# Attention over half of the queries at a time, all keys first, with the score maxima of each half carried by itself

## The chip, the cores and the metric

The kernel runs on one core of a Trainium2 chip. The number that counts is the device time of one launch in microseconds (us). Three runs of the kernel before gave 1272.42, 1275.05 and 1275.88 us, median 1275.05.

## What is computed

One transformer block in float32 on x of shape 8 x 512 x 128 (8 batches, 512 tokens, 128 features). Around it lie a layer norm with per-batch scale and shift, and gated residuals.

```python
q, k, v = proj(Wq), proj(Wk), proj(Wv)            # 16 heads of 8 dimensions
scores = q.k + q.rel_emb[clip(i - j, -128, 128)]  # content and relative position
attn = softmax(scores / sqrt(8));  local = attn @ v
sigma = elu(q) + 1
global_ = (sigma @ M) / (sigma @ z + 1e-6)        # linear attention
out = (gate * local + (1 - gate) * global_) @ Wo.T + bo
x = x + ga * out
x = x + gb * moe(layernorm(x) * (1 + cb) + sb)    # 32 experts, top 8, and a shared one
```

## The kernel before

The kernel is written by hand, one instruction stream for each engine, with semaphores between them; nothing is reordered by a planner. The order in the source is the order on the engine. The eight batches go through two alternating stages.

**attend(b)**, the attention of batch b. TensorE makes 64 score tiles of 128 keys by 32 queries and 16 heads (128 x 512 numbers) in three PSUM banks in turn (`full_scores`, line 1095 for the content part, line 1102 for the relative part). ScalarE takes the exponential of each (line 556). After eight tiles, a unit, TensorE multiplies the unit's probabilities with the values in four quarters, one behind every second tile (`values`, line 1118). A tile is "near" when its queries lie within one block of 128 from its keys: it then needs 16 relative products beside its 8 content products. A "far" tile has the relative part folded into its keys and needs only the 8. 40 tiles of 64 are near, 24 are far. Tile n may only start when the exponential of tile n-3 is done.

Between the tiles the next batch is prepared, at fixed tile numbers: `TURN_H`=18 turns the normed input, `MM_Q`=21 and `MM_K`=26 project queries and keys, `MM_V`=34 the values, `MM_LIN0`=42 and `MM_LIN1`=48 do the linear attention, `TURN_C`=52 turns the expert weights. Each TensorE step is followed by one of ScalarE (`bias_q`, `bias_k`, `copy_lead`, `exp_negative`) behind the exponential of the same tile (`exp_negative` behind that of tile 37), and by a chain on VectorE (`prepare`): q is cut into three bfloat16 pieces (lines 743 to 746), then k, then k with the far term added (line 763), then the values get their bias (line 769), and sigma is finished (line 773). Linear half 0 on TensorE waits for sigma. Meanwhile GpSimd builds two operands from the pieces, `content_op` (line 448) after the q pieces and `rel_op` (line 458) after a small table that SyncE's queue stores and loads again behind the k pieces (lines 329 and 337).

**after_attend(b)**, 18 slots. It turns and combines the heads, does the output projection and the second norm of batch b, runs the experts of batch b-1 (one block of gate, up, spread and down products per slot), and makes the score maxima of batch b+1: in slots 1 to 16 two `lead_scores` of all keys against a group of 16 queries (lines 1063 and 1074), reduced by VectorE (line 800). Batch 0 has no experts to run there. After slot 16 one transpose (line 1083) turns all maxima, VectorE negates them (line 805), and the queue stores them to memory (line 380) and loads them as one row of the query operand `qst` (line 386). Ahead of that the same queue has sent the 36 loads of keys and queries for batch b+1 (line 355), which start when attend(b) is over. attend(b+1) begins with a wait for those loads and for the maxima.

Of the kernel before, what the change touches and what calls it, by code (L numbers as in the profile page):

```python
# [63 lines left out]
NL = S // QL  # L64
TAIL_BANK, OUT_BANK = 6, 4
UNIT = 8
NU = KB * NG // UNIT
# [5 lines left out]

PREP_LINKS, OUT_LINKS, ROUTE_LINKS = 18, 5, 21


# [5 lines left out]
def build(nc, a, out):  # L82
    ctx = ExitStack()
    with ctx:
# [53 lines left out]
        rel_op = sb("rel_op", [P, S // HD, HP, HD], BF16)  # L138
        col_max = sb("col_max", [P, 2, NL], BF16)
        max_rows = sb("max_rows", [2 * NL, P], BF16)  # L140

# [138 lines left out]
        N_STACK = 2 * (len(PIECES) + 4 * len(RUNS))  # L280
        N_MAX = 2
        N_OPS = 4
# [14 lines left out]
        if LEAD_AT[-1] != NL:  # L297
            raise ValueError(f"NL is {LEAD_AT[-1]}")
        TURN_AT = len(LEADS)
        FIRST_BLOCK = 0  # L300
# [9 lines left out]
        def _(sp):  # L310
# [62 lines left out]

            def load_maxima(b):

                sp.wait_ge(max_in, ONE + 32 * b)
                sp.nop(nofuse=True)
                sp.wait_ge(max_rows_done, b + 1)
                for s in range(2):
                    sp.dma_start(max_dram[s].rearrange("a (u x) -> u a x", x=QL),  # L380
                                 max_rows[NL * s:NL * (s + 1), :].rearrange("u (a x) -> u a x", a=HP)
                                 ).then_inc(max_stored, 16)
                sp.wait_ge(max_stored, ONE + 32 * (b + 1))
                sp.nop(nofuse=True)
                for s in range(2):
                    sp.dma_start(qst[SLOT * s + MROW:SLOT * s + MROW + 1, s], max_dram[s:s + 1]).then_inc(max_in, 16)

# [125 lines left out]
        def _(act):  # L513
# [34 lines left out]
            def attend(b, prepare_next):  # L548
                for n in range(KB * NG):
                    kb, g, u = n // NG, n % NG, n // UNIT  # L550
# [99 lines left out]
        def _(dve):  # L650
# [144 lines left out]
            def lead_maxima(b, u):  # L795
                if u == 0:
                    dve.wait_ge(col_max_turned, ONE + b)
                dve.wait_ge(scores_a, ONE + NL * b + u + 1)
                pair = 2 * (u % NPAIR)
                dve.tensor_reduce(col_max[:, :, u], ps[:, pair:pair + 2, :], AX_X, ALU.max).then_inc(group_maxima, 1)  # L800

            def negate_maxima(b):
                dve.wait_ge(max_stored, ONE + 32 * b)
                dve.wait_ge(col_max_turned, ONE + b + 1)
                dve.tensor_scalar(max_rows[:].rearrange("r (a c i) -> r c a i", a=HP, c=2),
                                  bank[0].bitcast(BF16)[0:2 * NL, 0:P].rearrange("r (c a i) -> r c a i", a=HP, c=2),
                                  -1.0, None, ALU.mult).then_inc(max_rows_done, 1)
# [101 lines left out]
            def after_attend(b, feed, maxima_next):  # L909
# [71 lines left out]
            hand_over(0)  # L981
            for u in range(NL):
                lead_maxima(0, u)
            negate_maxima(0)
            prepare(1)
# [13 lines left out]
        def _(pe):  # L999
# [14 lines left out]
            def turn_h(b):  # L1014
                pe.wait_ge(h_done, ONE + b + 1)
                turn(lambda n: cut(bank[3], n), lambda n: x_pre[:, n, :], ident[:]).then_inc(h_turned, 1)

# [61 lines left out]

            def turn_col_max(b):  # L1080
                pe.wait_ge(group_maxima, NL * (b + 1))
                pe.nop(nofuse=True)
                pe.transpose(bank[0].bitcast(BF16)[0:2 * NL, 0:P], col_max[:].rearrange("p s u -> p (s u)"),
                             identb[:]).then_inc(col_max_turned, 1)
# [47 lines left out]
            def attend(b, prepare_next, fed=None):  # L1132
                pe.wait_ge(stacks_in, ONE + 16 * N_STACK * (b + 1))
                pe.nop(nofuse=True)
                pe.wait_ge(max_in, ONE + 16 * N_MAX * (b + 1))
                for n in range(KB * NG):
                    full_scores(b, n)
                    if n >= UNIT and n % UNIT in VALUES:
# [64 lines left out]
            def after_attend(b, feed, maxima_next):  # L1203
# [52 lines left out]
                for k in range(SLOTS):  # L1256
# [46 lines left out]
            pe.wait_ge(rel_lead_ready, 1)  # L1303
            for u in range(NL):
                lead_scores(0, [u])
            turn_col_max(0)
            pe.wait_ge(consts_ready, 4)
# [77 lines left out]
```

## Time and profile before

| | |
|---|---|
| median of three runs | 1275.05 us |
| the profiled execution | 1271.63 us |
| its span, first to last instruction | 1269.9 us |
| TensorE busy | 1119.7 us, 88% |
| VectorE busy | 701.5 us, 55% |
| ScalarE busy | 558.8 us, 44% |
| GpSimd busy | 337.0 us, 27% |
| mean granted TensorE clock | 0.964 |

The span is made of about nine periods: a start-up of 109 us, then one attend and one after_attend for each batch, together some 142 us (attend of batch 2 starts at 384.26 us, that of batch 3 at 525.91 us). A share of busy time is an average over stages of different kinds. What matters at a given place is which engine is waited for there. TensorE's busy time counts pipelined products whose ends are modelled, so distances between starts tell more than durations.

### The profile page before, as it was taken

How to read it: one execution, taken by the hardware profiler on the slowest of the kernel's cores; microseconds unless marked ns; L12 is line 12 of the kernel's file. 1: busy time of each engine (PE TensorE's matmuls, PEld its weight loads, DVE VectorE, ACT ScalarE, POOL GpSimd, SP SyncE). 2: the span in 40 equal slices, each digit the busy share in tenths (PEclk: the TensorE clock that was granted, in tenths of full speed). 3: DMA queues.
4: the chain of work that ended last, by engine and by line, in shares of the span. 5: the costliest groups of instructions: out<-in, count | busy, mean ns of one | idle time of the engine just before them, and what ended most of it. 6: DMA issues, size and time to landing. Idle time of an engine off the chain costs nothing. (4 is left out here: it accounts for less than half of the span.)

```text
span 1269.9 us, 34044 instructions
## 1 busy us (share of the span) xinstructions
PE 1119.7 (88%) x14724; PEld 654.9 (52%) x14724; DVE 701.5 (55%) x1311; ACT 558.8 (44%) x916; POOL 337.0 (27%) x233
## 2 busy tenths in 40 slices
PE   3286966698999989898999999898999999998898
PEld 1124742375446744575447744575447644575454
DVE  7892546653774377653775376653765377503432
ACT  2103620365426633465327633565327633564443
POOL 3600500051322423151322323151323232002333
PEclk9999995699999999999999999999999999999899
DMA  8610221021200231022201131022100131000000
GB/s 161 195 72 29 74 57 65 22 73 42 73 21 22 73 84 50 19 74 44 72 20 37 56 88 46 20 73 52 68 26 27 63 87 42 11 3 10 1 9 9
DMA packets 52021, 65.71 MB, mean 52 GB/s; under 512 B 17392, under 2 KB 46960, under 8 KB 47344
## 3 DMA queue, kind: packets, MB, share of 16 engines
q1 hardware_dynamic: 51872, 63.52, 17.7%
q8 instruction: 118, 1.93, 0.6%
q14 instruction: 31, 0.25, 0.1%
HBM read 44.50 MB, written 19.01 MB: 50 GB/s over the span
## 5 line engine op out<-in xcount | busy, mean ns | idle before, releaser
L556 ACT ACTIVATE probs<-ps 128x512 f32<-128x512 f32 x512 | 293.1, 598 | 189.8 <-PE ps L1102 161.9
L800 DVE TENSOR_REDUCE col_max<-ps 128x2 bf16<-128x1024 f32 x256 | 302.5, 1227 | 121.4 <-PE ps L1074 120.8
L471 POOL TENSOR_TENSOR probs<-probs,spread 128x512 f32<-128x512 f32 x128 | 163.6, 1278 | 538.0 <-DVE probs L815 496.2
L1102 PE MATMUL ps<-qrel,rel 128*128 128x32 bf16 x5120 | 210.4, 194 | 0.0
L574 ACT ACTIVATE probs<-ps 128x512 f32<-128x512 f32 x136 | 81.4, 599 | 247.2 <-PE ps L1164 247.1
L1102 PEld LDWEIGHTS ps<-qrel,rel 128*128 128x128 bf16 x5120 | 181.3, 102 | 0.0
L1118 PE MATMUL ps<-probs,v_ones 128*32 128x256 f32 x2048 | 158.6, 390 | 2.7 <-ACT probs L556 1.7
L1095 PE MATMUL ps<-qst,kst 128*128 128x64 bf16 x2560 | 134.9, 198 | 27.3 <-DMA qst<-max_rows_by_slot 25.5
L1197 PE MATMUL ps<-probs,wd 128*128 128x512 f32 x272 | 150.2, 640 | 0.0
L1095 PEld LDWEIGHTS ps<-qst,kst 128*128 128x128 bf16 x2560 | 102.5, 101 | 87.9 <-issue 50.8
L1063 PE MATMUL ps<-k_pc,content_op 64*128 64x512 bf16 x512 | 96.2, 428 | 37.8 <-DVE col_max L800 27.6
L815 DVE TENSOR_TENSOR probs<-ps,probs 128x512 f32<-128x512 f32 x136 | 93.0, 684 | 60.7 <-PE ps L1164 54.0
L580 ACT COPY spread<-ps 128x512 f32<-128x512 f32 x128 | 75.1, 587 | 71.8 <-PE ps L1185 71.8
L1074 PE MATMUL ps<-rel_lead,rel_op 64*64 64x512 bf16 x1024 | 96.2, 442 | 0.0
L956 DVE COPY probs<-ps 128x512 f32<-128x512 f32 x16 | 10.3, 686 | 143.0 <-PE ps L1118 143.0
L1063 PEld LDWEIGHTS ps<-k_pc,content_op 64*128 64x128 bf16 x512 | 20.7, 95 | 125.2 <-issue 124.7
L1162 PE MATMUL ps<-h_hi,wg_lo 128*128 128x512 f32 x136 | 75.0, 551 | 0.9 <-issue 0.9
L1095 PEld LDWEIGHTS ps<-qst,kst_far 128*128 128x128 bf16 x1536 | 53.2, 98 | 38.0 <-ACT probs L556 28.2
L458 POOL TENSOR_TENSOR rel_op<-lead,ownb 128x1024 bf16<-128x1024 bf16 x32 | 62.9, 1995 | 28.7 <-DMA lead<-q_lead_rows 28.7
L1095 PE MATMUL ps<-qst,kst_far 128*128 128x64 bf16 x1536 | 66.0, 194 | 0.6
L448 POOL TENSOR_TENSOR content_op<-q_pc,ownb 128x1024 bf16<-128x1024 bf16 x32 | 66.3, 2101 | 0.0
L1162 PE MATMUL ps<-h_hi,wu_lo 128*128 128x512 f32 x136 | 54.4, 400 | 8.0 <-DVE probs L815 8.0
(163 smaller groups left out, 1202.7 us busy)
## 6 DMA issues: line engine op xcount, KB each, us to landing
qst<-q_pieces SPq DMA_DIRECT2D x96, 64.0 KB
qrel<-q_pieces SPq DMA_DIRECT2D x32, 192.0 KB
qrel<-q_pieces SPq DMA_DIRECT2D x32, 128.0 KB
q_pieces<-q_pc SPq DMA_DIRECT2D x8, 384.0 KB, 3.0
k_pieces<-k_pc SPq DMA_DIRECT2D x8, 384.0 KB, 2.8
q_pieces<-q_even SPq DMA_DIRECT2D x8, 384.0 KB, 3.5
q_pieces<-q_odd SPq DMA_DIRECT2D x8, 384.0 KB, 4.4
k_pieces<-far_pc SPq DMA_DIRECT2D x8, 384.0 KB, 4.9
```

What stands on the lines that cost most here:

```text
L471: pool.tensor_tensor(inner[:, n % NINNER, :], gated[:, n % NGATED, :], spread[:, n % NSPREAD, :], ALU.mult).then_inc(inner_done, 1)
L556: act.activation(probs[:, u % 2, :, q0:q0 + QG], bank[n % NT].rearrange("p (h q) -> p h q", q=QG), ACT.Exp, scale=SCORE_SCALE).then_inc(ex ...
L574: act.activation(silu_g[:, n % 2, :], bank[4], ACT.Silu).then_inc(silu_done, 1)
L800: dve.tensor_reduce(col_max[:, :, u], ps[:, pair:pair + 2, :], AX_X, ALU.max).then_inc(group_maxima, 1)
L815: dve.tensor_tensor(gated[:, n % NGATED, :], bank[5], silu_g[:, n % 2, :], ALU.mult).then_inc(gated_done, 1)
L1063: pe.matmul(bank[pair + s], content_op[rows, 2 * u:2 * u + 2].rearrange("p c a i -> p (c a i)"), k_pc[rows, 0, :], start=True, stop=False, ...
L1074: last = pe.matmul(ps[SLOT * c:SLOT * (c + 1), pair + s, :], rel_op[rows, j].rearrange("p a i -> p (a i)"), rel_lead[rows, t0:t0 + S], sta ...
L1095: last = pe.matmul(dst.rearrange("p (s a q) -> p a s q", s=2, a=HP)[:, hp], cut(keys[:, hp, :], kb), qst[:, :, hp, QG * g:QG * (g + 1)], s ...
L1102: last = pe.matmul(by_query[:, :, j:j + 2], rel[:, t0:t0 + P], qrel[:, :, q0:q0 + 2], start=False, stop=(j == QG - 2), skip_group_check=True)
L1118: last = pe.matmul(ps[32 * j:32 * (j + 1), 4 + c, QU * half:QU * (half + 1)], v_ones[:, kb, 4 * c + j, :], probs[:, u % 2, 4 * c + j, :], ...
L1162: pe.matmul(dst, w_lo, h2_hi[:], start=True, stop=False)
L1197: pe.matmul(bank[7], wd[:, n, :], src, start=(n == 0), stop=(n == BLK)).then_inc(down_mm, 1)
```

## The change

The order of the 64 score tiles changes. Before, tile n belonged to key block n // 16 and query group n % 16. Now the first 32 tiles take query groups 0 to 7 (the first 256 queries) over all four key blocks, and the last 32 take groups 8 to 15. The preparation steps keep their tile numbers. Which tiles are near or far follows from the new order:

| | near tiles | far tiles |
|---|---|---|
| before | 0-7, 16-27, 36-47, 56-63 | 8-15, 28-35, 48-55 |
| after | 0-15, 20-23, 40-43, 48-63 | 16-19, 24-39, 44-47 |

The maxima are split in two in the same way. Those of the first 256 queries are turned after slot 9 into bank 6, negated at the start of slot 10, and go through memory by themselves. Those of the other 256 are turned after the last slot into bank 3. attend(b) waits for the first half at its start and for the second before tile 32. The experts' spread product, which uses bank 6, waits in the slots after 9 until the first half has been read; the turning of the next batch's normed input, which uses bank 3, waits until the second half has been read.

```diff
+MAX_BANK = (TAIL_BANK, 3)
+def tile_of(n):
+    half, rest = divmod(n, KB * NG // 2)
+    return rest // UNIT, half * UNIT + rest % UNIT
-        TURN_AT = len(LEADS)
+        TURN_AT = (9, len(LEADS))
 # SyncE's queue
-            load_maxima(0)
+            load_maxima(0, 0)
+            load_maxima(0, 1)
...
-                load_maxima(b + 1)
+                load_maxima(b + 1, 0)
+                load_maxima(b + 1, 1)
 # load_maxima(b, half)
-                sp.wait_ge(max_rows_done, b + 1)
+                sp.wait_ge(max_rows_done, 2 * b + half + 1)
...
 # VectorE, in slot k of after_attend
+                    if maxima_next and k == TURN_AT[0] + 1:
+                        negate_maxima(b + 1, 0)
...
-                    if maxima_next and k == TURN_AT:
-                        negate_maxima(b + 1)
+                    if maxima_next and k == TURN_AT[1]:
+                        negate_maxima(b + 1, 1)
 # TensorE: scores, values, attend
-                kb, g = n // NG, n % NG
+                kb, g = tile_of(n)
-                kb, half = u // 2, u % 2
+                half, kb = u // KB, u % KB
...
-                pe.wait_ge(max_in, ONE + 16 * N_MAX * (b + 1))
+                pe.wait_ge(max_in, ONE + 32 * (2 * b + 1))
                 for n in range(KB * NG):
+                    if n == KB * NG // 2:
+                        pe.wait_ge(max_in, ONE + 32 * (2 * b + 2))
+                        pe.nop(nofuse=True)
                     full_scores(b, n)
 # TensorE: slots of after_attend
+                    if maxima_next and k > TURN_AT[0]:
+                        return max_rows_done, 2 * b + 3
...
-                    if maxima_next and k == TURN_AT:
-                        turn_col_max(b + 1)
+                    if maxima_next and k == TURN_AT[0]:
+                        pe.wait_ge(sigmoid_done, b + 1)
+                        bank_free(3 * k + 2)
+                        turn_col_max(b + 1, 0)
+                    if maxima_next and k == TURN_AT[1]:
+                        turn_col_max(b + 1, 1)
```

The order of TensorE's instructions in attend(0), from behind the projection of q (tile 21) to the projection of k (tile 26). `qst,kst` with `qrel,rel` is a near tile, `kst_far` eight products for each far tile, `v_ones` a quarter of the values. Before:

```order
L1095 MATMUL ps<-qst,kst 128x2x32 x8
L1102 MATMUL ps<-qrel,rel 128x16x2 x16
L1095 MATMUL ps<-qst,kst 128x2x32 x8
L1102 MATMUL ps<-qrel,rel 128x16x2 x16
L1118 MATMUL ps<-probs,v_ones 32x256 x4
L1095 MATMUL ps<-qst,kst 128x2x32 x8
L1102 MATMUL ps<-qrel,rel 128x16x2 x16
L1095 MATMUL ps<-qst,kst 128x2x32 x8
L1102 MATMUL ps<-qrel,rel 128x16x2 x16
L1118 MATMUL ps<-probs,v_ones 32x256 x4
L1095 MATMUL ps<-qst,kst 128x2x32 x8
L1102 MATMUL ps<-qrel,rel 128x16x2 x16
```

And in the changed kernel, where line numbers are 18 higher:

```order
L1113 MATMUL ps<-qst,kst 128x2x32 x8
L1120 MATMUL ps<-qrel,rel 128x16x2 x16
L1113 MATMUL ps<-qst,kst 128x2x32 x8
L1120 MATMUL ps<-qrel,rel 128x16x2 x16
L1136 MATMUL ps<-probs,v_ones 32x256 x4
L1113 MATMUL ps<-qst,kst_far 128x2x32 x16
L1136 MATMUL ps<-probs,v_ones 32x256 x4
L1113 MATMUL ps<-qst,kst_far 128x2x32 x8
```

Five near tiles between the two projections have become two near and three far ones.

The order of SyncE's queue from the maxima of batch 0 to the load of the next input, with the semaphores that each row waits for. Before:

```order
L380 DMA max_rows_by_slot<-max_rows 32x8x16 [waits max_in,max_rows_done]
L380 DMA max_rows_by_slot<-max_rows 32x8x16
L386 DMA qst<-max_rows_by_slot 1x4096 [waits max_stored]
L386 DMA qst<-max_rows_by_slot 1x4096
L316 DMA x_pre<-in_x 128x4x128 [waits handed_over]
```

And now:

```order
L387 DMA max_rows_by_slot<-max_rows 16x8x16 [waits max_in,max_rows_done]
L387 DMA max_rows_by_slot<-max_rows 16x8x16
L393 DMA qst<-max_rows_by_slot 1x8x256 [waits max_stored]
L393 DMA qst<-max_rows_by_slot 1x8x256
L387 DMA max_rows_by_slot<-max_rows 16x8x16 [waits max_in,max_rows_done]
L387 DMA max_rows_by_slot<-max_rows 16x8x16
L393 DMA qst<-max_rows_by_slot 1x8x256 [waits max_stored]
L393 DMA qst<-max_rows_by_slot 1x8x256
L322 DMA x_pre<-in_x 128x4x128 [waits handed_over]
```

Each half makes the round trip by itself, one behind the other, and the next input is loaded behind both.

## Rows read from the trace of the kernel before

**Rows 1.** The page: busy time, share of the span, instructions.

```profile
PE 1119.7 (88%) x14724; PEld 654.9 (52%) x14724; DVE 701.5 (55%) x1311; ACT 558.8 (44%) x916; POOL 337.0 (27%) x233
```

**Rows 2.** Waits, all engines: us in total, times, longest us.

```profile
PE ps L1095 <- DMA qst<-max_rows_by_slot: 25.5, 8, 9.7
```

**Rows 3.** Timeline, TensorE, start of attend(2): start us, us, what, idle before.

```profile
379.51 0.24 PE L1083 MATMUL ps<-identb,col_max 128*64 128x128 bf16 x1
...
381.65 0.66 PE L1007 MATMUL ps<-ident,probs 128*128 128x128 f32 x4 [0.84 <-ACT probs L585]
384.26 0.61 PE L1095 MATMUL ps<-qst,kst 128*128 128x64 bf16 x8 [1.96 <-DMA qst<-max_rows_by_slot]
...
385.19 0.59 PE L1095 MATMUL ps<-qst,kst 128*128 128x64 bf16 x8
...
387.38 0.41 PE L1095 MATMUL ps<-qst,kst 128*128 128x64 bf16 x8 [0.20 <-ACT probs L556]
```

**Rows 4.** Timeline, ScalarE, the same place.

```profile
385.44 1.28 ACT L556 ACT_TABLE_LOAD   x1 [3.84 <-PE ps L1102]
```

**Rows 5.** Timeline, TensorE, starts of attend(0) and attend(1).

```profile
109.53 0.61 PE L1095 MATMUL ps<-qst,kst 128*128 128x64 bf16 x8 [9.67 <-DMA qst<-max_rows_by_slot]
241.56 0.61 PE L1095 MATMUL ps<-qst,kst 128*128 128x64 bf16 x8 [4.38 <-DMA qst<-max_rows_by_slot]
```

**Rows 6.** Timelines ahead of those: VectorE 237.87, SyncE's queue 100.21 and 107.49.

```profile
237.87 0.69 DVE L831 TENSOR_TENSOR h_lo<-probs,h_hi 128x512 fp32r<-128x512 f32 x1
...
100.21 0.82 SPq L380 DMA_DIRECT2D max_rows_by_slot<-max_rows  x2
107.49 0.53 SPq L386 DMA_DIRECT2D qst<-max_rows_by_slot  x2
```

**Rows 7.** Timeline, TensorE, attend(2), tiles 21 to 42.

```profile
402.73 1.12 PE L1020 MATMUL ps<-h_t,wq 128*128 128x512 f32 x2
403.69 0.40 PE L1095 MATMUL ps<-qst,kst 128*128 128x64 bf16 x8
...
405.81 0.41 PE L1095 MATMUL ps<-qst,kst 128*128 128x64 bf16 x8
...
408.68 1.10 PE L1020 MATMUL ps<-h_t,wk 128*128 128x512 f32 x2
...
413.56 0.64 PE L1095 MATMUL ps<-qst,kst_far 128*128 128x64 bf16 x16
...
414.70 0.41 PE L1095 MATMUL ps<-qst,kst_far 128*128 128x64 bf16 x8
414.94 1.14 PE L1025 MATMUL ps<-wv,h_t 128*128 128x128 f32 x8
...
423.94 0.74 PE L1036 MATMUL ps<-mz,sigma 128*128 128x144 f32 x4
```

**Rows 8.** Timeline, ScalarE, attend(2), behind the projection of k.

```profile
409.88 0.69 ACT L532 ACTIVATE k_t<-ps,bk 128x512 f32<-128x512 f32 x1 [0.41 <-PE ps L1020]
...
411.50 4.24 ACT L556 ACTIVATE probs<-ps 128x512 f32<-128x512 f32 x8
```

**Rows 9.** Timeline, VectorE, attend(2), the chain from k to sigma.

```profile
410.70 0.75 DVE L743 CAST k_pc<-k_t 128x512 bf16<-128x512 f32 x1 [3.25 <-ACT k_t L532]
...
415.81 2.26 DVE L746 TENSOR_TENSOR k_pc<-rest,k_pc 128x512 bf16<-128x512 f32 x1
...
421.49 0.68 DVE L773 SCALAR_TENSOR_TENSOR sigma<-q_t,sigma 128x512 f32<-128x512 f32 x1
```

**Rows 10.** Timeline, GpSimd, the same stretch.

```profile
409.27 8.25 POOL L448 TENSOR_TENSOR content_op<-q_pc,ownb 128x1024 bf16<-128x1024 bf16 x4
421.50 7.98 POOL L458 TENSOR_TENSOR rel_op<-lead,ownb 128x1024 bf16<-128x1024 bf16 x4 [3.98 <-DMA lead<-q_lead_rows]
```

**Rows 11.** Timelines of attend(4): VectorE at k's last piece and at sigma, GpSimd between.

```profile
699.33 2.26 DVE L746 TENSOR_TENSOR k_pc<-rest,k_pc 128x512 bf16<-128x512 f32 x1
704.89 6.04 POOL L458 TENSOR_TENSOR rel_op<-lead,ownb 128x1024 bf16<-128x1024 bf16 x3 [3.85 <-DMA lead<-q_lead_rows]
705.01 2.32 DVE L773 SCALAR_TENSOR_TENSOR sigma<-q_t,sigma 128x512 f32<-128x512 f32 x1
```

More of the change, by code:

```diff
@@ L138, in build @@
         rel_op = sb("rel_op", [P, S // HD, HP, HD], BF16)
-        col_max = sb("col_max", [P, 2, NL], BF16)
-        max_rows = sb("max_rows", [2 * NL, P], BF16)
+        col_max = sb("col_max", [P, 2, 2, NL // 2], BF16)
+        max_rows = sb("max_rows", [NL, 2, P], BF16)
         v_ones = sb("v_ones", [P, KB, H, 32])
@@ L280, in build @@
         N_STACK = 2 * (len(PIECES) + 4 * len(RUNS))
-        N_MAX = 2
         N_OPS = 4
@@ L372, in load_stacks, with load_maxima @@
                     raise ValueError(f"N_STACK is {issued}")
-            def load_maxima(b):
-                sp.wait_ge(max_in, ONE + 32 * b)
+            def load_maxima(b, half):
+                columns = slice(half * S // 2, (half + 1) * S // 2)
+                sp.wait_ge(max_in, ONE + 32 * (2 * b + half))
                 sp.nop(nofuse=True)
-                sp.wait_ge(max_rows_done, b + 1)
+                sp.wait_ge(max_rows_done, 2 * b + half + 1)
                 for s in range(2):
-                    sp.dma_start(max_dram[s].rearrange("a (u x) -> u a x", x=QL),
-                                 max_rows[NL * s:NL * (s + 1), :].rearrange("u (a x) -> u a x", a=HP)
+                    sp.dma_start(max_dram[s, :, columns].rearrange("a (u x) -> u a x", x=QL),
+                                 max_rows[NL // 2 * s:NL // 2 * (s + 1), half, :].rearrange("u (a x) -> u a x", a=HP)
                                  ).then_inc(max_stored, 16)
-                sp.wait_ge(max_stored, ONE + 32 * (b + 1))
+                sp.wait_ge(max_stored, ONE + 32 * (2 * b + half + 1))
                 sp.nop(nofuse=True)
                 for s in range(2):
-                    sp.dma_start(qst[SLOT * s + MROW:SLOT * s + MROW + 1, s], max_dram[s:s + 1]).then_inc(max_in, 16)
+                    sp.dma_start(qst[SLOT * s + MROW:SLOT * s + MROW + 1, s, :, columns],
+                                 max_dram[s:s + 1, :, columns]).then_inc(max_in, 16)
             def store_out(b):
@@ L549, in attend @@
                 for n in range(KB * NG):
-                    kb, g, u = n // NG, n % NG, n // UNIT
+                    (kb, g), u = tile_of(n), n // UNIT
                     if n % UNIT == 0:
@@ L796, in lead_maxima, with negate_maxima @@
                 if u == 0:
-                    dve.wait_ge(col_max_turned, ONE + b)
+                    dve.wait_ge(col_max_turned, ONE + 2 * b)
                 dve.wait_ge(scores_a, ONE + NL * b + u + 1)
                 pair = 2 * (u % NPAIR)
[L800 to L806, printed above, removed]
+                dve.tensor_reduce(col_max[:, u // (NL // 2), :, u % (NL // 2)], ps[:, pair:pair + 2, :], AX_X, ALU.max).then_inc(group_maxima, 1)
+            def negate_maxima(b, half):
+                if b > 0:
+                    dve.wait_ge(max_stored, ONE + 32 * (2 * b + half - 1))
+                dve.wait_ge(col_max_turned, ONE + 2 * b + half + 1)
+                dve.tensor_scalar(max_rows[:, half, :].rearrange("r (a c i) -> r c a i", a=HP, c=2),
+                                  bank[MAX_BANK[half]].bitcast(BF16)[0:NL, 0:P].rearrange(
+                                      "r (c a i) -> r c a i", a=HP, c=2),
                                   -1.0, None, ALU.mult).then_inc(max_rows_done, 1)
@@ L982, in _ @@
             for u in range(NL):
+                if u == NL // 2 + 1:
+                    negate_maxima(0, 0)
                 lead_maxima(0, u)
-            negate_maxima(0)
+            negate_maxima(0, 1)
             prepare(1)
@@ L1015, in turn_h @@
                 pe.wait_ge(h_done, ONE + b + 1)
+                pe.nop(nofuse=True)
+                pe.wait_ge(max_rows_done, 2 * b)
                 turn(lambda n: cut(bank[3], n), lambda n: x_pre[:, n, :], ident[:]).then_inc(h_turned, 1)
@@ L1078, in lead_scores, with turn_col_max @@
                     last.then_inc(scores_a, 1)
-            def turn_col_max(b):
-                pe.wait_ge(group_maxima, NL * (b + 1))
+            def turn_col_max(b, half):
+                pe.wait_ge(group_maxima, NL * b + NL // 2 * (half + 1))
                 pe.nop(nofuse=True)
-                pe.transpose(bank[0].bitcast(BF16)[0:2 * NL, 0:P], col_max[:].rearrange("p s u -> p (s u)"),
-                             identb[:]).then_inc(col_max_turned, 1)
+                pe.transpose(bank[MAX_BANK[half]].bitcast(BF16)[0:NL, 0:P],
+                             col_max[:, half].rearrange("p s u -> p (s u)"), identb[:]).then_inc(col_max_turned, 1)
             def full_scores(b, n):
-                kb, g = n // NG, n % NG
+                kb, g = tile_of(n)
                 dst = bank[n % NT]
@@ L1134, in attend @@
                 pe.nop(nofuse=True)
-                pe.wait_ge(max_in, ONE + 16 * N_MAX * (b + 1))
+                pe.wait_ge(max_in, ONE + 32 * (2 * b + 1))
                 for n in range(KB * NG):
+                    if n == KB * NG // 2:
+                        pe.wait_ge(max_in, ONE + 32 * (2 * b + 2))
+                        pe.nop(nofuse=True)
                     full_scores(b, n)
@@ L1304, in _ @@
             for u in range(NL):
+                if u == NL // 2 + 1:
+                    turn_col_max(0, 0)
                 lead_scores(0, [u])
-            turn_col_max(0)
+            turn_col_max(0, 1)
             pe.wait_ge(consts_ready, 4)
```

## The prediction, made before the changed kernel ran

> **What bounds the kernel now.** I read the page first: TensorE is busy 88% of the span, the others 55% or less [rows 1]. So a gain has to come out of TensorE's waits, and a loss has to go into them. The waits come next: eight waits for the maxima's row, one at the start of each attend, 25.5 us in all [rows 2]. In time order, attend(2) starts 1.96 us after TensorE had its last work done, and its first tiles are 0.93 us apart (384.26 to 385.19); the first exponential has to wait for a table load of 1.28 us, which starts only after tile 0, and so tile 3 starts at 387.38 [rows 3, 4]. Last I read attend(2) between tile 21 and tile 42, because the change keeps the preparation's tile numbers while it swaps near and far tiles under them. There the projection of k starts at 408.68 and linear half 0 at 423.94, 15.26 us later; VectorE ends sigma at 422.17 (421.49 + 0.68), 13.5 us after that projection [rows 7, 9]. The wait that is not there now has a margin of 1.8 us, and in attend(4) sigma ends 1.6 us later still, with a duration of 2.32 us instead of 0.68 [rows 11].
>
> **The change, part by part.**
>
> *The wait at the start of attend.* The first half's row is made after slot 9 of 18, some 30 us ahead of the end of the stage, so in batches 1 to 7 it is there when attend starts. What is late next is TensorE's own last work. For batches 2 to 7 the whole idle time goes: 25.5 - 9.67 - 4.38 = 11.4 us [rows 2, 5]. In batch 1 the split of h2 ends at 237.87 + 0.69 = 238.56 and attend waits for it too, so 241.56 - 238.6 = 3.0 us are gained of 4.38 [rows 5, 6]. In batch 0 nothing is: there the store of the maxima, issued at 100.21, let the next load go only at 107.49, since the last of the 36 operand loads were still ahead of it; the first half's store is issued behind the same loads and lands with them. I take 0 (bounds 0 and 2). Sum 14.4 us.
>
> *The clock at the start.* At full speed near tiles stand 0.73 us apart; the 0.93 of rows 3 is TensorE at its lower level of 1.2 GHz after the idle time. Without the idle time it may stay at 2.4 GHz, but tile 3 then waits for the table load, so of 3 x 0.2 us in each of six batches little is left: I take 0.5 us (0 to 1.5).
>
> *The order of tiles.* The number of near and far tiles, 40 and 24, and every product are unchanged. With a quarter of the values, two near tiles take 405.81 - 403.69 = 2.12 us and two far ones 414.70 - 413.56 = 1.14 [rows 7]; ScalarE needs 0.6 per tile, so in far stretches it is about even and any extra work of it there shows. Two things change.
>
> First, q's projection to k's now spans two near and three far tiles, not five near: 0.96 + 2.12 + 1.14 + 0.29 = 4.5 us against 5.95. From k's projection to linear half 0 it is thirteen far and three near tiles, not eight and eight: TensorE's work there is 12.5 us against 15.1 (5 x 0.49 less). TensorE comes earlier to the place where it needs sigma.
>
> Second, ScalarE's work behind tile 26 now lies in a far stretch: from the start of the projection to the next exponential are 411.50 - 408.68 = 2.8 us [rows 7, 8]. In near tiles ScalarE had room for it. Followed tile by tile (tile n after the exponential of n-3, which is 0.6 long) this costs TensorE 0.35 us at tile 30, 0.3 at 31, 0.35 at 33 with its quarter of the values, and nothing from 34 on but the wait of the unit's end: 1.1 us, and TensorE is at linear half 0 at 13.6 us after k's projection.
>
> Sigma isn't ready then. GpSimd's `content_op` runs beside VectorE's cutting of k, and there each VectorE instruction takes 2.26 us instead of 0.69: it ends 0.3 to 0.55 us behind one of GpSimd's four, 2.06 us each (415.81 + 2.26 = 418.07 against 409.27 + 8.25 = 417.52) [rows 9, 10]. `content_op` ends 14.8 us after q's projection starts; with 4.5 us between the projections that is 10.3 after k's (8.8 before). k's last piece then ends between 8.8 (the first cast slips in ahead of GpSimd) and 10.85, and the far term has to wait for `content_op` in any case: sigma is done 14.3 us after k's projection if nothing else is in its way. But `rel_op` starts 3.3 to 3.4 us behind k's last piece (421.50 against 418.07; 704.89 against 701.59) [rows 9 to 11], at 12.1 us, when the last far piece is still to be cut. It holds that to 14.6 and then sigma, its own second instruction ending at 16.2, to 16.7. If `rel_op` is later than the last far piece, sigma alone is held, to 15.0 or 15.5. Sigma: 15.0 to 16.8 us after k's projection, against 13.5 to 15.1 before.
>
> TensorE therefore spends 15.1 to 16.9 us on 12.5 us of work, where it spent 15.26 on 15.1. With 0.5 us of waits for ScalarE in the other far stretches of before, of which most goes, the loss is 2.1 to 3.9 us in each of the seven batches that prepare another. Both ends rest on rows and neither is nearer; I take 3.0, and 21 us in all (15 to 27).
>
> The Trainium skill (GPSIMD Engine Reference, Specifications) says that GpSimd's SBUF interfaces are shared with VectorE, with contention for VectorE instructions that have two SBUF inputs or run in a two-port mode. Sigma's instruction has two SBUF inputs and the trace agrees: 2.32 us beside GpSimd, 0.68 without [rows 9, 11]. By that rule the values' bias, with one input in PSUM, is not held, which is how it stands above; were it held too, sigma would be 2 us later.
>
> *Added instructions.* One more transpose in each after_attend, 0.17 us of TensorE (0.24 long, the next product follows 0.17 behind) [rows 3], 1.0 us in the six stages that TensorE bounds; in that of batch 0 and at the start it lies beside waits for VectorE. The negation is on VectorE, which idles in each slot. The first half's transpose waits for the slot's copy of spread, which is done while the down product runs. The experts' spread of slot 10 waits for the negation, which VectorE does first in that slot, with two lead scores and six products of TensorE ahead. The wait and the nop at tile 32: 0.05 us each. Together 1.4 us.
>
> *SyncE's queue.* Behind the second half's transfers stand the load of the next x (needed at tile 18, some 18 us later) and the stores. In batch 0 they come 3 to 4 us later, which still leaves about 10. No cost.
>
> *Sum.* -14.4 - 0.5 + 21 + 1.4 = +7.5 us. The profiled execution took 1271.63 us, 3.4 below the median, so it would be 1279.1, and the median 1275.05 + 7.5 = 1282.5.
>
> **The rivals.**
>
> *VectorE keeps up: faster.* If sigma is done when TensorE comes at 13.6 us, only ScalarE's 1.1 us are lost less the 0.5, 4.4 us in seven batches: -14.9 + 4.4 + 1.4 = -9, 1266 us. It decides at each linear half 0: below some 2.1 us of loss per batch the change gains. For it: sigma was free of GpSimd in three of seven batches. Against it: `content_op`'s end alone, 10.3 us, puts sigma at 14.3.
>
> *The early end of the range: no change.* Sigma is held only once in every batch, 2.1 us each: -14.9 + 15 + 1.4 = +1.5, 1276.5 us.
>
> *The clock falls at the new wait.* TensorE idles 2 to 3 us in the middle of attend, as long as at the start of attend now, where three tiles of 0.93 follow [rows 3]. That would add 0.6 us in each of seven batches: 1286.5 us. The chain of waits would be the same.
>
> *The early row doesn't come early.* If the first half's store stays behind the operand loads until the stage's end, the start waits on as before: 1282.5 + 14.4 = 1297. Against it: the operand loads need some 57 us of a stage of about 80.
>
> **How the numbers follow.** Forecast with sigma late, 0.43; the same with the lower clock, 0.19; no change, 0.18; VectorE keeps up, 0.17; the row late, 0.03. Forecast time 1282.5 us. The range 1268 to 1290 takes in the loss per batch from 0.9 to 4.1 us and leaves out the fastest part of the second case and the last one; the forecast's own is 1277 to 1289. A measurement of this kernel tells no change from one of over 0.3%, 3.8 us, either way. Slower by over that 0.64, within 0.19, faster 0.17.
>
> **What would show it.** The wait of TensorE for the maxima's row falls to that of batch 0, about 10 us. In its place stands one of linear half 0 (the matmuls of mz and sigma) for VectorE's sigma, seven times 1.5 to 3.5 us. K's projection to linear half 0 takes 15.1 to 16.9 us, q's to k's 4.5. GpSimd's `rel_op` starts before sigma. The page's clock row shows fewer or moved falls. The forecast is wrong if linear half 0 hardly waits, or if attend starts as late as before.

## The result, and the profile after

The changed kernel is slower: 1306.37 us median of 4 runs (1303.7 to 1307.58) against 1275.03 (1272.42 to 1275.88). The ratio is 1.0246, 95% interval 1.0225 to 1.0268. The prediction had the direction, but 31 us of loss lie outside its range, where it forecast 7.5. The profiled execution took 1306.09 us, 34.5 more than that of before; its span is 34.3 us longer.

The page of the changed kernel, to be held against [rows 1]:

```profile
span 1304.2 us, 34157 instructions
PE 1129.6 (87%) x14732; PEld 659.4 (51%) x14732; DVE 732.6 (56%) x1319; ACT 559.4 (43%) x916; POOL 346.0 (27%) x233
PEclk9999895699999899999999899999999899999899
```

TensorE has 8 more products and is busy 10 us longer, VectorE has 8 more instructions and is busy 31 us longer, and GpSimd is busy 9 us longer on the same 233 instructions. So instructions of VectorE and GpSimd have become longer, and TensorE's share has fallen: it waits more. The clock row shows dips in mid-span at places where that of before has none.

The waits of the changed kernel that answer to [rows 2] (us in total, times, longest us):

```profile
PE ps L1054 <- DVE sigma L783: 61.1, 8, 25.0
PE ps L1113 <- DMA qst<-max_rows_by_slot: 11.4, 1, 11.4
```

The wait for the maxima's row happens once, in batch 0, and no more in batches 1 to 7. In its place stands the wait of linear half 0 for sigma. Its longest, 25.0 us, belongs to the start-up and was there before (25.7 us, that one alone). The other seven are 36.1 us together, 5.2 each on average (2.6 to 5.9), where I had said 1.5 to 3.5.

The start of attend(2), TensorE, against [rows 3]:

```profile
394.99 0.66 PE L1023 MATMUL ps<-ident,probs 128*128 128x128 f32 x4 [0.84 <-ACT probs L595]
395.48 0.40 PE L1113 MATMUL ps<-qst,kst 128*128 128x64 bf16 x8
396.21 0.40 PE L1113 MATMUL ps<-qst,kst 128*128 128x64 bf16 x8
...
398.40 0.41 PE L1113 MATMUL ps<-qst,kst 128*128 128x64 bf16 x8 [0.57 <-ACT probs L566]
```

The first tile follows TensorE's last transpose after 0.49 us, and the next one 0.73 us after that: no idle time, full clock. The table load still holds tile 3, which starts 2.92 us after tile 0 (3.12 before), so the better clock is worth little there, as forecast.

Around linear half 0 of attend(2), TensorE, against [rows 7]:

```profile
415.44 1.12 PE L1038 MATMUL ps<-h_t,wq 128*128 128x512 f32 x2
419.90 1.10 PE L1038 MATMUL ps<-h_t,wk 128*128 128x512 f32 x2
...
439.18 1.30 PE L1054 MATMUL ps<-mz,sigma 128*128 128x144 f32 x4 [5.82 <-DVE sigma L783]
```

Between the projections are 4.46 us (forecast 4.5). TensorE is at linear half 0 at 439.18 - 5.82 = 433.36, 13.5 us after k's projection (forecast 13.6), and then idles 5.82 us. From k's projection to the half are 19.3 us; the forecast was 15.1 to 16.9. VectorE and GpSimd over the same stretch, against [rows 9, 10]:

```profile
422.38 2.26 DVE L754 TENSOR_TENSOR rest<-k_t,k_pc 128x512 f32<-128x512 f32 x1
...
431.64 0.69 DVE L754 TENSOR_TENSOR rest<-k_t,far_pc 128x512 f32<-128x512 f32 x1
432.36 2.07 DVE L755 CAST far_pc<-rest 128x512 bf16<-128x512 f32 x1
434.47 2.26 DVE L756 TENSOR_TENSOR far_pc<-rest,far_pc 128x512 bf16<-128x512 f32 x1
436.65 0.68 DVE L779 TENSOR_TENSOR x_pre<-ps,bv 128x512 f32<-128x512 f32 x1
437.25 1.77 DVE L783 SCALAR_TENSOR_TENSOR sigma<-q_t,sigma 128x512 f32<-128x512 f32 x1
```

```profile
421.97 8.76 POOL L458 TENSOR_TENSOR content_op<-q_pc,ownb 128x1024 bf16<-128x1024 bf16 x4
432.26 8.52 POOL L468 TENSOR_TENSOR rel_op<-lead,ownb 128x1024 bf16<-128x1024 bf16 x4 [1.53 <-DMA lead<-q_lead_rows]
```

`rel_op` starts at 432.26, 12.36 us after k's projection. The cast of the far term's rest starts 0.10 us later and is held (2.07 us); so are the last far piece (2.26) and sigma (1.77). Only the values' bias, which reads PSUM, takes its 0.68. Sigma is done at 439.02. Three instructions are held, each for as long as one of GpSimd's four runs beside it, where the prediction counted at most two. I call such an instruction caught. Not all batches are alike; in attend(3) `rel_op` comes a little later against the chain:

```profile
579.75 0.69 DVE L756 TENSOR_TENSOR far_pc<-rest,far_pc 128x512 bf16<-128x512 f32 x1
580.96 1.78 DVE L783 SCALAR_TENSOR_TENSOR sigma<-q_t,sigma 128x512 f32<-128x512 f32 x1
...
579.82 8.38 POOL L468 TENSOR_TENSOR rel_op<-lead,ownb 128x1024 bf16<-128x1024 bf16 x4 [2.16 <-DMA lead<-q_lead_rows]
```

There it starts at 579.82, just after the last far piece (579.75), so only sigma is held, and the half starts 16.1 us after k's projection.

What the wait does to the clock stands in the windows (us, then busy us of TensorE, its loads, VectorE, ScalarE and GpSimd, the granted clock, DMA share, GB/s):

```profile
395.00:434.00 39.00, 37.27 (x868) 27.81 (x868) 25.13 (x76) 29.03 (x49) 13.46 (x8) 1.00 0.21 63
436.00:442.00 6.00, 2.83 (x36) 2.24 (x36) 4.24 (x7) 0.58 (x1) 4.78 (x3) 0.50 0.21 68
442.50:464.00 21.50, 21.38 (x532) 16.16 (x532) 1.29 (x5) 12.10 (x21) 0.00 (x0) 1.00 0.01 3
```

TensorE idles from 433.36 to 439.18. From 436 to 442 us the granted clock is 0.50, which is 1.2 GHz, also after the end of the wait. In each of the seven batches it is low for 6.8 us. At the starts of attend(2) to attend(7), where it was low for 3.4 us before (6.8 once), it no longer falls.

The books, read from the starts of attend and of the value products in both traces, close on the span:

| | before | after | difference |
|---|---|---|---|
| start of attend(0) | 109.5 | 110.9 | +1.4 |
| first tile to last value product, mean of attend(0) to (6) | 61.7 | 68.5 | 7 x 6.8 = +47.5 |
| the same, attend(7) | 56.8 | 56.3 | -0.5 |
| from there to the next attend, sum of 7 | 551.8 | 537.7 | -14.1 |
| last value product to the end | 119.4 | 119.5 | +0.1 |
| span | 1269.9 | 1304.2 | +34.3 |

So the gain is as forecast (-14.4, with 1.0 for the added transposes), and the loss in the seven attends that prepare a next batch is 6.8 us each instead of 3.0. Where in the attend it lies, the traces show too. From the projection of k to linear half 0 there are the waits, 36.1 us. From the start of half 0 to the last value product TensorE has no wait of over 0.15 us, and yet takes 25.0 to 26.2 us. The kernel with `content_op` behind sigma (below), which has the same products there and whose clock doesn't fall, takes 23.6 to 23.8. That is 11.8 us over the seven batches, and it is the price of the low clock. The two make 47.9 of the 47.5 us.

### The profile page after: what moved, and what is told of

It reads as the page before. It is cut to its first block and busy times, and to the rows that moved or that the text cites. A ratio compares the mean times of both kernels' runs of the same rounds, so it can differ in the third digit from the quotient of the medians.

```text
span 1304.2 us, 34157 instructions
## 1 busy us (share of the span) xinstructions
PE 1129.6 (87%) x14732; PEld 659.4 (51%) x14732; DVE 732.6 (56%) x1319; ACT 559.4 (43%) x916; POOL 346.0 (27%) x233
## 5 line engine op out<-in xcount | busy, mean ns | idle before, releaser
L1136 PE MATMUL ps<-probs,v_ones 128*32 128x256 f32 x2048 | 162.9, 399 | 0.9
L1113 PE MATMUL ps<-qst,kst 128*128 128x64 bf16 x2560 | 131.5, 195 | 16.6 <-DMA qst<-max_rows_by_slot 11.4
L827 DVE TENSOR_TENSOR probs<-ps,probs 128x512 f32<-128x512 f32 x136 | 92.8, 682 | 60.8 <-PE ps L1185 54.1
L968 DVE COPY probs<-ps 128x512 f32<-128x512 f32 x16 | 10.3, 686 | 163.8 <-PE ps L1136 163.8
L468 POOL TENSOR_TENSOR rel_op<-lead,ownb 128x1024 bf16<-128x1024 bf16 x32 | 68.2, 2161 | 12.1 <-DMA lead<-q_lead_rows 12.1
L1054 PE MATMUL ps<-mz,sigma 128*128 128x144 f32 x64 | 16.9, 405 | 62.5 <-DVE sigma L783 61.1
L458 POOL TENSOR_TENSOR content_op<-q_pc,ownb 128x1024 bf16<-128x1024 bf16 x32 | 69.9, 2212 | 0.0
```

The source lines that it names most:

```text
L827: dve.tensor_tensor(gated[:, n % NGATED, :], bank[5], silu_g[:, n % 2, :], ALU.mult).then_inc(gated_done, 1)
L1113: last = pe.matmul(dst.rearrange("p (s a q) -> p a s q", s=2, a=HP)[:, hp], cut(keys[:, hp, :], kb), qst[:, :, hp, QG * g:QG * (g + 1)], s ...
L1136: last = pe.matmul(ps[32 * j:32 * (j + 1), 4 + c, QU * half:QU * (half + 1)], v_ones[:, kb, 4 * c + j, :], probs[:, u % 2, 4 * c + j, :], ...
```

## The experiments

The first theory: TensorE waits for sigma because in the new order it comes earlier, and `rel_op` of GpSimd holds up to three of VectorE's instructions ahead of sigma; the rest of the loss is the clock that falls in that wait. Rivals: the far stretches are slower in themselves (ScalarE behind, or the longer far runs), or the split of the maxima costs something, or the slots of the new order let the linear halves come at a bad place for everything behind them. All ratios are to the kernel before, on the same chip.

### One half of the change each

The maxima in halves, with the tiles in the old order; the second half is awaited before tile 8:

```diff
-    half, rest = divmod(n, KB * NG // 2)
-    return rest // UNIT, half * UNIT + rest % UNIT
+    return n // NG, n % NG
...
-                half, kb = u // KB, u % KB
+                kb, half = u // 2, u % 2
...
-                    if n == KB * NG // 2:
+                    if n == UNIT:
```

> Maxima in halves as in the changed kernel, but tiles in the order of the kernel before; the second half is waited for before tile 8, the first tile of the second 256 queries. Theory A (the loss is the new tile order moving TensorE's work away from between k's projection and linear half 0, the split itself gains): attend(1) to attend(7) start 2 us earlier each as measured in the changed kernel (14.4 us in all), batch 0 1.4 us later, k's projection to linear half 0 stays at 15.3 us; the second half's row lands about 3 us after attend's start, ahead of tile 8 (6 us): 1275 - 13 = 1262 us. Rival B (the split costs: waits in the expert slots, queue, second wait): 1275 us or more, with a wait at tile 8.

Measured: 1257.2 us (1256.09 to 1257.6) against 1274.47, ratio 0.9867 (0.9852 to 0.9881). Linear half 0 starts 15.25 to 15.36 us after k's projection, as before, and the attends take 61.3 to 61.8 us. The waits:

```profile
PE ps L1053 <- DVE sigma L782: 25.6, 1, 25.6
PE ps L1112 <- DMA qst<-max_rows_by_slot: 10.2, 1, 10.2
```

The wait of half 0 for sigma is that of the start-up alone; in the seven attends there is none. The split of the maxima by itself is a gain of 17 us, with no wait of its own; 1262 us was expected. The profiled execution of before was 3.4 us below its median, so by the spans of the two profiles (1255.0 against 1269.9) the gain is 14.8 us. In the old order tile 8 comes some 7 us into attend, and the second half's row is there by then: its load shows no wait of its own.

The new order of tiles, with the maxima undivided (the kernel before with these lines):

```diff
+def tile_of(n):
+    half, rest = divmod(n, KB * NG // 2)
+    return rest // UNIT, half * UNIT + rest % UNIT
...
-                    kb, g, u = n // NG, n % NG, n // UNIT
+                    (kb, g), u = tile_of(n), n // UNIT
...
-                kb, g = n // NG, n % NG
+                kb, g = tile_of(n)
...
-                kb, half = u // 2, u % 2
+                half, kb = u // KB, u % KB
```

> The new tile order alone, maxima undivided as before. Theory A: every attend that prepares another is 5 to 8 us longer (47 us in all, as in the changed kernel), the start waits stay as before: 1275 + 47 = 1322 us, wait of linear half 0 for sigma 60 us as in the changed kernel. Rival B (part of the loss belongs to the split): clearly under 1322, about 1300.

Measured: 1320.97 us (1320.81 to 1322.64), ratio 1.0368 (1.0351 to 1.0385).

```profile
PE ps L1042 <- DVE sigma L779: 60.7, 8, 25.7
PE ps L1101 <- DMA qst<-max_rows_by_slot: 26.4, 8, 10.9
```

Both waits are there, the old and the new one. The order alone costs 46.5 us, the split alone gains 17.3, together -17.3 + 46.5 = +29.2; the change itself measured +31.3. The two parts add up to some 2 us. The whole loss belongs to the order.

### The new order without the wait

The changed kernel with both linear halves later, where sigma is long done, and the turn of the expert weights behind them:

```diff
-        TURN_H, MM_Q, MM_K, MM_V, EXP_NEG, MM_LIN0, MM_LIN1 = 18, 21, 26, 34, 37, 42, 48
+        TURN_H, MM_Q, MM_K, MM_V, EXP_NEG, MM_LIN0, MM_LIN1 = 18, 21, 26, 34, 37, 52, 56
...
-            TURN_C = 52
+            TURN_C = 60
```

> The changed kernel with the two linear halves behind tiles 52 and 56 instead of 42 and 48 and the turn of the expert weights behind 60 instead of 52. Theory A: TensorE reaches tile 52 some 9 us after tile 42, 3 us after sigma is done, so the wait of about 5 us and the clock's fall go: 1306 - 7 x 6.5 = 1260 us. Rival C (TensorE in far stretches is held by ScalarE, or the new order costs by itself whatever the preparation does): over 1280.

Measured: 1257.4 us (1256.53 to 1259.17), ratio 0.9871 (0.9857 to 0.9886). The wait of linear half 0 is that of batch 0 alone, and the half has no idle time ahead of it:

```profile
PE ps L1054 <- DVE sigma L783: 25.3, 1, 25.3
```

```profile
426.75 0.74 PE L1054 MATMUL ps<-mz,sigma 128*128 128x144 f32 x4
```

VectorE is held as in the changed kernel; in this attend two instructions are caught, the last far piece and sigma:

```profile
417.26 0.43 DVE L755 CAST far_pc<-rest 128x512 bf16<-128x512 f32 x1
417.72 2.26 DVE L756 TENSOR_TENSOR far_pc<-rest,far_pc 128x512 bf16<-128x512 f32 x1
420.51 1.77 DVE L783 SCALAR_TENSOR_TENSOR sigma<-q_t,sigma 128x512 f32<-128x512 f32 x1
```

Over all batches sigma is done 15.9 to 19.2 us after k's projection, as in the changed kernel, but TensorE asks for it only at 21.95. The attends take 61.3 to 61.8 us and the clock doesn't fall in them. So neither the far stretches nor the long instructions cost anything by themselves: all of the 6.8 us per batch needs the wait. It is the same time as with the old order and split maxima.

### What holds sigma

The changed kernel, with GpSimd's `rel_op` held until sigma is done:

```diff
             def rel_operands(b):
                 pool.wait_ge(lead_in, 16 * (b + 1))
+                pool.nop(nofuse=True)
+                pool.wait_ge(sigma_done, ONE + b + 1)
```

> The changed kernel, with GpSimd's rel_op waiting until sigma is done. Theory A with contention as the reason of sigma's lateness: the far pieces and sigma take 0.43, 0.69 and 0.68 us again instead of about 2.1 each; sigma 14.6 to 15 us after k's projection instead of 19.1, a wait of 1.5 us is left at linear half 0 and TensorE's clock may not fall: 1306 - 7 x 4.5 = 1275, or 1268 with the clock. Rival D (VectorE's chain is slow by itself, or content_op alone makes it so): under 1 us per batch gained, over 1298.

Measured: 1275.9 us (1273.79 to 1277.19, 10 runs), ratio 1.0009 (1.0 to 1.0018).

```profile
421.71 0.43 DVE L757 CAST far_pc<-rest 128x512 bf16<-128x512 f32 x1
422.17 0.69 DVE L758 TENSOR_TENSOR far_pc<-rest,far_pc 128x512 bf16<-128x512 f32 x1
...
423.38 0.68 DVE L785 SCALAR_TENSOR_TENSOR sigma<-q_t,sigma 128x512 f32<-128x512 f32 x1
```

```profile
424.14 7.44 POOL L470 TENSOR_TENSOR rel_op<-lead,ownb 128x1024 bf16<-128x1024 bf16 x4 [4.07 <-DVE sigma L785]
```

```profile
424.21 0.73 PE L1056 MATMUL ps<-mz,sigma 128*128 128x144 f32 x4 [1.51 <-DVE sigma L785]
```

The three held instructions are back at 0.43, 0.69 and 0.68 us, and `rel_op` is 7.44 us long instead of 8.52. Sigma is done 14.81 us after k's projection in every batch, and the wait is 1.5 us instead of 2.6 to 5.9. The kernel is then 30 us faster than the changed one and level with that of before: what loss is left, the wait of 1.5 us and the clock, is as large as the gain of the split. The time is that of the forecast's "no change" case (1276.5 us), but not its mechanism, as there sigma was to be caught once. The attends show the price of the clock, too: they take 63.2 us in batches 0, 3 and 6, where it doesn't fall, and 64.4 to 64.8 in 1, 2, 4 and 5, where it is low for 3.4 us. So one such fall costs some 1.4 us, and the wait itself the 1.7 us above 61.5.

The control is the same edit in the kernel before.

> Control: the kernel before with rel_op after sigma. Sigma comes 13.5 us after k's projection in all batches instead of up to 15.2, but TensorE arrives only at 15.25 us. Theory A: no change, 1275 us within 0.3%. If the contention cost time by itself in the kernel before, it would be 3 us or more faster.

Measured: 1272.87 us (1271.02 to 1274.74, 10 runs), ratio 0.9986 (0.9977 to 0.9996), within 0.3% of no change. Sigma is then done at 13.49 us in all batches instead of 13.5 or 15.2, and half 0 starts at 15.25 instead of 15.25 to 15.37. The wait for `rel_op` isn't a gain in itself; it is one only where TensorE waits for sigma.

### The wait in the old order

The kernel before, with linear half 0 four tiles earlier, so that TensorE comes ahead of sigma without any change of the order:

```diff
-        TURN_H, MM_Q, MM_K, MM_V, EXP_NEG, MM_LIN0, MM_LIN1 = 18, 21, 26, 34, 37, 42, 48
+        TURN_H, MM_Q, MM_K, MM_V, EXP_NEG, MM_LIN0, MM_LIN1 = 18, 21, 26, 34, 37, 38, 48
```

> The kernel before (old tile order, undivided maxima) with linear half 0 behind tile 38 instead of 42: TensorE comes to it 3.5 us earlier, 11.8 us after k's projection, and nothing else changes. Theory A (a fixed chain on VectorE meets an earlier TensorE): it waits until sigma, 13.5 or 15.1 to 15.2 us after k's projection, 1.8 to 3.5 us in each of seven batches, and where the wait is long the clock falls for another 1 us: 1275 + 20 = 1295 us (1288 to 1302). Rival E (the new tile order has a cost of its own, by its far stretches or its data): this kernel stays within 5 us of 1275.

Measured: 1309.58 us (1308.32 to 1310.33), ratio 1.0271 (1.0255 to 1.0286). The mechanism is the same; the size missed: 1295 (1288 to 1302) was expected. TensorE comes 11.15 us after k's projection instead of 11.8, sigma is caught in five of the seven batches, and the clock costs more.

```profile
PE ps L1036 <- DVE sigma L773: 51.3, 8, 25.5
```

```profile
436.94 1.30 PE L1036 MATMUL ps<-mz,sigma 128*128 128x144 f32 x4 [4.14 <-DVE sigma L773]
```

```profile
436.50:442.50 6.00, 5.56 (x92) 4.33 (x92) 2.80 (x5) 1.58 (x3) 5.75 (x3) 0.50 0.09 29
```

The seven waits are 25.8 us, but the time is 35 us longer. The clock is low for 6.8 us in six of the seven attends, and here it is low while TensorE has work: 5.56 of 6.00 us busy. The seventh, attend(6), is the control that gives the clock's price. Its wait is as long as that of attend(3), 2.49 against 2.48 us, but no fall follows it:

```profile
583.19 1.30 PE L1036 MATMUL ps<-mz,sigma 128*128 128x144 f32 x4 [2.48 <-DVE sigma L773]
...
1024.33 0.73 PE L1036 MATMUL ps<-mz,sigma 128*128 128x144 f32 x4 [2.49 <-DVE sigma L773]
```

```profile
583.19:611.40 28.21, 28.09 (x620) 20.45 (x620) 4.05 (x9) 14.97 (x26) 7.41 (x4) 0.89 0.09 29
1024.34:1050.50 26.16, 26.04 (x620) 19.25 (x620) 2.52 (x9) 14.97 (x26) 7.15 (x4) 1.00 0.08 28
```

The same 620 products, from half 0 to the end of the attend, take 28.1 us with the fall and 26.1 without. Against attend(6) the six falls cost 1.4 to 2.0 us each, 9.8 in all, close to the 9 us that the waits leave of the 35.

### Where GpSimd's work belongs

The changed kernel, with `content_op` held until sigma is done, and `rel_op` behind it:

```diff
             def content_operands(b):
                 pool.wait_ge(scores_a, ONE + NL * b)
+                pool.nop(nofuse=True)
+                pool.wait_ge(sigma_done, ONE + b + 1)
```

> The changed kernel with both of GpSimd's operands, content_op and rel_op, made only after sigma is done. Theory A: the whole chain from k to sigma runs free, about 9 us after k's projection, TensorE comes at 13.3 us and doesn't wait, the clock doesn't fall: 1257 us, as with the linear halves moved. Rival F (content_op isn't what holds k's pieces, or the later operands hold up the lead scores of the next stage): 1270 us or more.

Measured: 1255.45 us (1255.34 to 1259.45), ratio 0.9857 (0.9839 to 0.9875).

```profile
412.58 0.69 DVE L785 SCALAR_TENSOR_TENSOR sigma<-q_t,sigma 128x512 f32<-128x512 f32 x1 [2.01 <-ACT sigma L554]
```

```profile
413.35 7.44 POOL L460 TENSOR_TENSOR content_op<-q_pc,ownb 128x1024 bf16<-128x1024 bf16 x4 [8.85 <-DVE sigma L785]
```

```profile
402.36 1.10 PE L1040 MATMUL ps<-h_t,wk 128*128 128x512 f32 x2
...
415.65 0.61 PE L1056 MATMUL ps<-mz,sigma 128*128 128x144 f32 x3
```

With GpSimd out of the way sigma is done at 10.9 us; what it waits for is ScalarE's exponential. Linear half 0 starts 13.29 us after k's projection, which is TensorE's own arrival: the forecast's 13.6 for a stretch that no trace of before had shown. `content_op` takes 7.44 us alone against 8.76 beside VectorE. The new order is then as good as the old one with split maxima, 1255 against 1257 us.

Whether the two gains add up: the old order with split maxima and this wait.

> Maxima in halves with the tile order of the kernel before (e1), and GpSimd's operands after sigma as in e6. Theory A: neither order has a cost of its own once TensorE doesn't wait for sigma: the same as e6 and e1, 1255 to 1257 us. Rival G (one of the orders is better, by ScalarE's waits in long far stretches): 3 us or more below e6.

Measured: 1262.63 us (1261.54 to 1264.89), ratio 0.9909 (0.9894 to 0.9925), a miss: 1255 to 1257 was expected. The attends take 62.2 us instead of 61.3. In the old order TensorE did not wait for sigma, so nothing was to be gained. And GpSimd's operands, which come later now, catch other instructions: `rel_op` runs beside VectorE's last steps of the linear attention, and the turn of the expert weights on TensorE waits for these.

```profile
424.25 7.44 POOL L469 TENSOR_TENSOR rel_op<-lead,ownb 128x1024 bf16<-128x1024 bf16 x4
...
428.23 1.64 DVE L791 TENSOR_SCALAR linear_den<-linear_den,one_minus_gate 128x32 f32<-128x32 f32 x1
429.91 0.42 DVE L792 TENSOR_TENSOR linear_odd<-ps,linear_den 128x256 f32<-128x256 f32 x1
...
430.59 0.40 PE L1024 MATMUL ps<-identb,combine_pc 128*96 128x128 bf16 x4 [0.72 <-DVE linear_odd L792]
```

In the split-only kernel the same `TENSOR_SCALAR` takes 0.24 us, and there is no such wait. It comes once in each of attend(1) to attend(6), and each of these is 0.9 us longer between half 0 and the last value product, 5.3 us in all, against 5.4 between the two kernels. That `rel_op` is the reason is read from the trace; no run takes it away.

### A version that is faster than both

The kernel of `content_op` behind sigma, with a one-column exponential at the end of each after_attend, so that the table load which held tile 3 is done ahead of attend:

```diff
+                if maxima_next:
+                    act.activation(early_exp[:], gate[:], ACT.Exp)
```

> e6 (both of GpSimd's operands after sigma) with one exponential of a single column on ScalarE at the end of each after_attend, so that its table is loaded before the first scores are there. Theory: attend's tile 3, which now waits 0.57 us for the exponential of tile 0 behind a table load of 1.28 us, starts without a wait: 7 x 0.6 = 4 us less than e6, about 1252 us. Rival: the load was hidden or comes back in another place: as e6, 1255 to 1257 us.

> The same kernel as e6, to compare e8 and e10 with on one chip: 1255 to 1257 us.

Measured: 1253.99 us (1252.56 to 1254.64), ratio 0.9837 (0.9819 to 0.9855), beside the kernel without this line, run again on the same chip, at 1257.83 us (1256.62 to 1259.84), ratio 0.987 (0.9852 to 0.9889).

```profile
381.75 1.28 ACT L635 ACT_TABLE_LOAD   x1
```

```profile
382.28 0.40 PE L1118 MATMUL ps<-qst,kst 128*128 128x64 bf16 x8
...
384.47 0.40 PE L1118 MATMUL ps<-qst,kst 128*128 128x64 bf16 x8
```

In batches 2 to 6 the attends take 60.8 us instead of 61.5: tile 3 starts at 384.47, 2.19 us (3 x 0.73) after tile 0, and doesn't wait for the table. The gain is 3 to 4 us. The two runs of the kernel without the line (1255.45 and 1257.83) are 2.4 us apart, with the first attend starting at 108.3 us in the one profile and at 113.3 in the other; what moves the start-up load is open.

## Why the prediction was wrong

**Right.** The wait at the start of attend: -14.4 us, and -14.1 in the books, where the added transposes are already in it. What is late next there, TensorE's own last work, was right too. The clock at the start: it stays at full speed, and the table load eats the gain. Q's projection to k's: 4.46 us for 4.5. TensorE's arrival at linear half 0: 13.45 us for 13.6, though in part by luck: of the 1.1 us of waits for ScalarE the trace shows 0.44 in attend(2), and its work is 13.0 us where I had 12.5 (and 15.1 less 5 x 0.49 is 12.65). The two errors nearly cancel. That sigma isn't ready then, that the wait stands at that line seven times, and that `rel_op` starts ahead of sigma (12.36 to 12.99 us for 12.1). The queue cost nothing in batches 1 to 7.

**The step that failed** is "Sigma: 15.0 to 16.8 us after k's projection". The mechanism was right and its size was not: sigma is done at 19.1 to 19.2 us in five batches, 17.5 in one and 15.9 in one. So the term of the sum that rests on it, 3.0 us per batch and 21 in all (15 to 27), was too small: measured are 6.8 and 47.5. Two sizes in the step were off.

- *`content_op` kept its length.* The step put its end 10.3 us after k's projection, with 8.25 us for it. But more of it now lies beside k's cutting, and it takes 8.76 us; it ends at 10.83. All that is released by it, the far term first, is 0.5 us later than worked out.
- *One instruction more was caught.* I let `rel_op` find the last far piece at the earliest. With the far term half a microsecond later, and `rel_op` only some 0.3 later than the 12.1 us that I had for it, it finds the cast ahead of that piece. The cast starts at 12.46 us in every batch; `rel_op` starts at 12.36 to 12.44 in the batches with sigma at 19.2. Without a catch sigma is done at 14.8 us (the kernel with `rel_op` behind sigma), with one at 15.9, with two at 17.5, with three at 19.2: 1.1 to 1.7 us each. What decides is some tenths of a microsecond and less: in the traces of the changed kernel and of the order-only one three are caught with `rel_op` at 12.36 to 12.45, two at 12.46 to 12.81, one at 12.99 and at 13.93. I took 3.0 us from bounds of 2.1 and 3.9, and these bounds assumed the place of `rel_op` in the chain, whose error was as large as the distance between two steps of it. The late bound had to hold one catch more: 1.7 us per batch, 12 us in all, would have put the forecast near 1294, and the 11.8 us of the clock are about the rest.

The Trainium skill (GPSIMD Engine Reference, Specifications) says that GpSimd shares its SBUF interfaces with VectorE, with contention for VectorE instructions that have two SBUF inputs or run in a two-port mode. The traces agree again: 2.26 us against 0.69 for the subtraction and 1.77 against 0.68 for sigma, while the bias with its PSUM input stays at 0.68. Its rule would have sigma held, as the prediction had it; it was the number of instructions caught that was miscounted.

**The rival that was right beside it** is "the clock falls at the new wait". I gave it 0.6 us per batch, worked out from three tiles after the start. It is low for 6.8 us in all seven, and costs 1.2 to 2.4 us in each. Three readings agree. Against the kernel with `content_op` behind sigma, the stretch behind half 0 is 11.8 us longer over the seven. In the kernel with `rel_op` behind sigma, an attend with a fall of 3.4 us stands beside others without and is 1.4 us longer. In the old order with the earlier half, a fall of 6.8 us costs 1.4 to 2.0. So of the 47.5 us three quarters are waits for sigma (36.1) and one quarter is the clock behind them (11.8).

**Smaller misses.** Batch 0 starts 1.4 us later instead of at the same time. On SyncE's queue two loads of a half row are issued in 1.31 us, where two of a whole took 0.53; whether that is what delays batch 0 no run settled, since that start also moves by 5 us between runs of one kernel. The new order without the wait has attends within 0.2 us of those of the old one (61.5 against 61.3), so ScalarE's waits ahead of linear half 0 cost next to nothing in the end.

**The rival "VectorE keeps up"** gave 1266 us. With VectorE made to keep up (`content_op` behind sigma, or the halves later) the kernels take 1255 to 1258, some 9 us less. Half of that is ScalarE's net 4.4 us, which it still paid and which hardly show; some 3 us more are the profile of before, from which the sum was read, lying that much below its median.

## What to carry to other kernels

Where a chain of short VectorE instructions runs beside a long GpSimd operation, work out which of them each GpSimd instruction catches, count one more than that at the late end, and let the lengths of both grow. A GpSimd operation that is moved catches what then runs beside it: in the old order the same move cost 5 us. If the order of work brings a consumer nearer to such a chain, move the consumer or the GpSimd operation in the same edit: here either move turned +31 us into -16 to -19. And a change of two parts should be timed part by part: this one held a gain of 17 us and a loss of 46.

## What the runs showed of the hardware beyond what I expected

- GpSimd's four instructions of `content_op` take 7.44 us alone and 8.76 beside VectorE (8.25 in [rows 10], with less of VectorE's work beside them): the contention slows both sides.
- The cast with a single SBUF input is held as well: 2.00 to 2.16 us beside GpSimd, 0.43 without.
- An idle time of 1.5 us of TensorE in the middle of an attend was followed by a low clock in four batches of seven, of 3.4 us each. Of 17 waits of 4 to 6 us (changed kernel, order only, half 0 earlier) 16 were followed by 6.8 us at 1.2 GHz and one by 3.4. Four waits of 2.5 to 3.1 us were followed by 6.8 us twice, by 3.4 once and by no fall once. So the length of a wait alone does not tell what the clock does.
- Two transfers of a half row take SyncE's queue 1.25 to 1.34 us to issue, against 0.53 for two of a whole one:

```profile
522.98 1.31 SPq L393 DMA_DIRECT2D qst<-max_rows_by_slot  x2
```
